# Adding the two chunks of the mixer's squares on VectorE before TensorE sums them over channels

### Which function is being tuned?

```python
y = ys.transpose(1, 0, 2, 3) + D[None, None, :, None] * xs
y = y.reshape(b, l, D_INNER)                       # D_INNER = 256
y = y * silu(z)
y = y * jax.lax.rsqrt(jnp.mean(y * y, axis=-1, keepdims=True) + EPS) * norm_w
return y @ out_proj_w.T
...
return x + _mamba2(x, ...)
```

### What does the change do?

A new VectorE function `sum_halves` adds the two chunks of squares of a pair of sequences in place. It is called for pair 0 ahead of `add_slots(e, 0)` and for pair 1 behind it, in the first three groups. TensorE waits for these sums and multiplies only the summed chunk with the ones, half as many products. Its `sum_squares(g)` moves from in front of `slot_up(e, 6, e_at)` to behind it. The last group is unchanged.

```diff
+            def sum_halves(g, p):
+
+                dve.wait_ge(s["y_sq_ready"], g * GP + p + 1)
+                at = pair_cols(p)
+                v.tensor_tensor(y_sq[:, 0, at], y_sq[:, 0, at], y_sq[:, 1, at], ALU.add).then_inc(s["y_sum_ready"], 1)
+
...
                     inverses(f, 1)
+                sum_halves(g, 0)
                 add_slots(e, 0)
+                sum_halves(g, 1)
                 if f >= 0:
                     scales_in(f, 1)
                     round_2(f, 0)
...
                 if p is None:
                     pe.wait_ge(s["y_g_ready"], (g + 1) * GP)
-                    pe.wait_ge(s["y_sq_ready"], (g + 1) * GP)
+                    pe.wait_ge(s["y_sum_ready"], (g + 1) * GP)
                     for b in range(GB):
-                        for j in range(JI):
-                            ins = mm(bank[5][:, b:b + 1], y_sq[:, j, b * L:(b + 1) * L], ones[:, 0:1],
-                                     start=(j == 0), stop=(j == JI - 1))
+                        ins = mm(bank[5][:, b:b + 1], y_sq[:, 0, b * L:(b + 1) * L], ones[:, 0:1],
+                                 start=True, stop=True)
...
                 out_proj(g, 0)
                 out_proj(g, 1)
+                slot_up(e, 6, e_at)
                 sum_squares(g)
-                slot_up(e, 6, e_at)
                 slot_down(e, 4, e_at)
```

More of the change, by code:

```diff
@@ L234, in build @@
             xr_psum x_tap_ready x_conv_ready x_ready bc_psum bc_ready z_psum z_ready xD_ready xs_T_psum x_dt_ready g_psum g_copied scan_done mix_ready
-            y_psum y_g_ready y_sq_ready ss_psum ms_ready yr_ready out_proj_psum r_grp_ready res_b2_ready
+            y_psum y_g_ready y_sq_ready y_sum_ready ss_psum ms_ready yr_ready out_proj_psum r_grp_ready res_b2_ready
             rT_psum rT_ready e_psum e_ready ssq1 rr1 q1_ready q1T_psum q1T_ready h_psum h_pre_ready h_act_ready
```

### What does the profiler show before the change?

One profiled execution on the slowest core, in us unless ns is written; L12 is line 12 of the kernel. 1 busy time (PEld: TensorE's weight loads), 2 busy tenths in 40 slices (PEclk: granted clock), 3 DMA queues, 4 the chain that ended last, 5 costly groups with the idle time before them and its releaser, 6 DMA issues.

```text
span 234.2 us, 5132 instructions
## 1 busy us (share of the span) xinstructions
PE 203.0 (87%) x1748; PEld 159.3 (68%) x1748; DVE 158.9 (68%) x408; ACT 146.2 (62%) x355; POOL 53.3 (23%) x81
## 2 busy tenths in 40 slices
PE   3486999989989998999999999999996997944663
PEld 2325899746868995478899845889993665831552
DVE  1769402347659224779998568899867789589982
ACT  1781439579924368899853679988345562478701
POOL 6103100953300122330104013302222200243300
PEclk9995899999999999999999999999997999995569
DMA  6995000003100000040000000500000000000003
GB/s 171 333 237 166 3 0 4 0 3 106 77 0 0 3 3 0 1 185 1 3 0 3 3 0 35 193 1 4 0 3 27 20 0 0 3 1 0 1 0 90
DMA packets 10248, 9.84 MB, mean 42 GB/s; under 512 B 2040, under 2 KB 8396, under 8 KB 9840
## 3 DMA queue, kind: packets, MB, share of 16 engines
q1 hardware_dynamic: 9514, 9.36, 12.4%
q0 software_dynamic: 48, 0.13, 0.2%
q10 hardware_dynamic: 662, 0.03, 0.2%
HBM read 8.44 MB, written 1.07 MB: 41 GB/s over the span
## 4 chain that ended last, share of the span: by engine, by line
PE 74%; DVE 13%; ACT 4%; issue 3%; DMA 3%; SPq 0%; POOL 0%; DVEq 0%
PE bank L1393 11%; PE bank L1362 7%; PE bank L1334 6%; PE bank L1336 5%; PE bank L1335 5%; PE bank L1519 3%; PE bank L1508 3%; PE bank L1465 3%; PE bank L1466 3%; PE bank L1467 3%; PE bank L1360 3%; PE bank L1609 2%; DMA x_tok<-in_x 2%; PE bank L1530 2%; DVE up_lo L796 2%
## 5 line engine op out<-in xcount | busy, mean ns | idle before, releaser
L526 ACT ACTIVATE hid<-bank,slot_bias 128x128 f32<-128x128 f32 x128 | 36.3, 375 | 23.3 <-PE bank L1336 17.2
L1393 PE MATMUL bank<-down,hid 128*128 x256 | 35.1, 281 | 0.0
L1334 PE MATMUL bank<-x_hi,up_hi 128*128 128x128 f16 (+1 forms) x144 | 30.8, 247 | 2.3 <-DVE up_lo L796 2.2
L1393 PEld LDWEIGHTS bank<-down,hid 128*128 128x128 f32 x256 | 31.1, 192 | 0.1
L1335 PE MATMUL bank<-x_lo,up_hi 128*128 128x128 f16 (+1 forms) x144 | 30.8, 247 | 0.0
L1336 PE MATMUL bank<-x_hi,up_lo 128*128 128x128 f16 (+1 forms) x144 | 30.6, 246 | 0.0
L1362 PE MATMUL bank<-down,hid_s 128*128 128x128 f32 x128 | 18.5, 288 | 0.0
L1334 PEld LDWEIGHTS bank<-x_hi,up_hi 128*128 (+1 forms) x144 | 14.9, 103 | 5.0 <-issue 4.2
L421 POOL TENSOR_TENSOR y_r<-y_ms,minus_half 128x4 f32<-128x4 f32 (+1 forms) x5 | 5.3, 1059 | 52.5 <-DVE y_ms L1058 52.5
L1362 PEld LDWEIGHTS bank<-down,hid_s 128*128 128x128 f32 x128 | 15.5, 191 | 1.9
L998 DVE SCALAR_TENSOR_TENSOR xbc<-bank,conv_w_sb,xbc 128x508 f32<-128x508 f32 (+2 forms) x24 | 16.3, 728 | 0.6 <-ACT xbc L580 0.5
(11 more groups left out here) (260 smaller groups left out, 492.3 us busy)
## 6 DMA issues: line engine op xcount, KB each, us to landing
dA_bc<-dA_dram SPq DMA_DIRECT2D x3, 1024.0 KB, 4.7
x_tok<-in_x SPq DMA_DIRECT2D x4, 256.0 KB, 4.3
up_nat<-in_L_cond_ew SPq DMA_DIRECT2D x1, 1024.0 KB, 7.9
out_dram<-y_out SPq DMA_DIRECT2D x3, 256.0 KB, 2.3
w_nat<-in_L_ffn_w SPq DMA_DIRECT2D x2, 256.0 KB, 3.5
in_nat<-in_L_attn_in_proj_w SPq DMA_DIRECT2D x1, 384.0 KB
up_nat<-in_L_cond_sw SPq DMA_DIRECT2D x1, 256.0 KB, 5.7
down<-in_L_cond_sw SPq DMA_DIRECT2D x1, 256.0 KB, 8.2
```

What stands on the lines that cost most here:

```text
L526: ins = act.activation(hid[:, u % 4, at], bank[u % 2][:, at], ACT.Gelu_apprx_tanh, bias=slot_bias[:, b, k, c:c + 1], scale=1.0 / (XS * WS))
L1334: mm(dst, w_hi, m_hi, start=True, stop=False)
L1393: ins = mm(dst, hid[:, u % 4, c * L:(c + 1) * L], down[:, bass.ds(e_at[u] + c * DM, DM)], start=(c == 0), stop=(c == HC - 1))
```

### How long did it take before?

| what | value |
|---|---|
| median of 3 runs | 238.78 us (238.11 to 242.51) |
| the profiled execution's own time | 235.88 us |
| its span | 234.2 us |
| TensorE busy (matmul) | 203.0 us, 87% |
| TensorE weight load busy | 159.3 us, 68% |
| VectorE busy | 158.9 us, 68% |
| ScalarE busy | 146.2 us, 62% |
| GpSimd busy | 53.3 us, 23% |
| chain that ended last: TensorE, VectorE, ScalarE | 74%, 13%, 4% |

### What did the forecast say?

The prediction took TensorE to set the pace in the three looping groups. Saving 0.84 us in each, 2.5 us in three, with VectorE's additions nearly all in idle time, gave 238.78 - 2.5 = 236.3 us, between 234.9 and 238.7.

### Did it help?

Change in run time: -1.2%.

| what | before | after |
|---|---|---|
| median of the runs on one chip | 237.75 us (6 runs) | 234.31 us (6 runs) |
| the profiled execution's own time | 235.88 us | 234.38 us |
| its span | 234.2 us | 232.6 us |

The ratio of after to before is 0.9879, with a 95% interval of 0.9833 to 0.9926: the changed kernel is 1.2% faster, between 0.7% and 1.7%, less than 2%. The ratio and its interval are formed without the executions that were over 1.5% above the fastest of their kernel (here 242.51 and 238.50 us); the ratio of the medians is another number, 0.9855. The median of 234.31 us lies 0.6 us under the low end of the predicted range.

What follows compares the result with a forecast made beforehand.

Steps and rivals of the forecast that it cites:

- The size of the passes: Sum over channels, three looping groups: 16 passes last 1.68 us, eight should last 0.84 us; gain 2.5 us in three.
- VectorE's additions: Two 128x256 additions on VectorE, about 0.35 us each; idle 0.63 us before the mean square swallows nearly all of 0.70 us.
- The order of handovers: Second addition ends near 122.3, TensorE reaches the sum about 122.8; residual's rows end near 126.7, before TensorE's transposes.
- The path to a slower kernel: VectorE holds the handover, its 0.70 us lands on the chain three times: about 240.9 us; slower by over 2% given 0.03.
- the last subtraction: Whole kernel: the three groups' gain reaches the end, 238.78 - 2.5 = 236.3 us.

### Why the mechanism was right and the number was not

**The main cause.** In each of the three groups that run through the loop, TensorE makes 8 passes instead of 16 in the sum of squares (a pass is a weight load and a matmul; a float32 product takes two), and TensorE is what the chain of waits follows there without a gap. The time from one group's step projection, its products with four output columns, to the next group's fell by 0.81, 0.80 and 0.81 us, 2.42 us together, out of a measured ratio of 0.9879 (0.9833 to 0.9926), which is 1.8 to 4.0 us of 237.75. Four kernels separate the parts. With the sum moved and nothing else, the three groups took 130.61 us (130.36 before) and the time was that of before (ratio 1.0001). With the additions and 8 passes but no move, they took 128.12 us and the ratio was 0.9873. With 8 passes and no additions (one chunk of squares left out) they took 127.95 us, against 127.94 us in the changed kernel. With additions and move but all 16 passes they were back at 130.64 us and a ratio of 1.0014. So the passes left out are the gain.

**The size of the passes.** The prediction took 0.84 us for eight passes, half of the 1.68 us that 16 took, and the sum of eight measured 0.84 us. Taking them away in the new place, behind the up projection, is worth more, 0.90 us in a group (130.64 - 127.94 = 2.70 us in three), and the move itself costs 0.08 us. The two nearly cancel, and 0.84 us times three, 2.5 us, came within 0.1 us of the 2.42 us in the trace. The reason given, that such a product is paid by its weight load and not by its single column, fits: each pass has a 128x128 weight and one output column, and passes followed each other at 0.84 / 8 = 0.105 us. The output projection's 16 passes, with float32 weights of the same size but 128 columns each, took 1.79 us, 0.112 us a pass: 128 times the columns cost 0.007 us more. The Trainium skill, in "TensorE: Matmul & The Clock Gate", section "LDWEIGHTS (loading the stationary operand)", gives the load as its columns divided by 1.2 in nanoseconds, which would be an estimate of 0.107 us for 128 columns. The distance from pass to pass, 0.105 us, agrees with it; the record of one such load doesn't, as it lasts 0.19 us here and overlaps the next.

**VectorE's additions.** The prediction took 0.35 us each, half of an operation twice as wide, and said that VectorE's idle time would swallow them. They took 0.40 and 0.41 us: half the elements aren't half the time (0.69 us for 512 elements a partition, 0.40 us for 256), so a part of the time doesn't shrink with the elements, by an estimate from these two about 0.12 us. It made no difference, as VectorE's 0.31 us of idle time before the adding of slots and 0.63 us before the mean square hold the 0.81 us. The Trainium skill, in "VectorE: DVE Perf Modes", section "The TRN2 errata — SBUF-src ops pay a fixed extra latency per instruction", gives a float32 addition of two tensors as (N + 151) / 0.96 ns, measured at N = 512 and 2048. An estimate by it is 0.42 us for N = 256 and 0.69 us for N = 512; the traces show 0.40 to 0.41 us, a little less, and 0.69 us (for a multiplication).

**The order of handovers.** The prediction had the second addition end before TensorE reached the sum, and had the residual's rows ready before the transposes. In the changed kernel's second group the addition ended 0.91 us before the sum began (122.08 and 122.99), and the rows 1.31 us before the transposes (126.75 and 128.06). The prediction looked for the moment at which TensorE "comes to the sum", and took the end of the block in front of it. TensorE starts to load the weights sooner: in the kernel before, 0.27 us ahead of the end of the output projection. In the changed kernel this makes no difference, as its first load starts at 122.78, 0.70 us behind the addition's end. With the additions and 8 passes but the sum left in its old place, the addition ended 0.24 us before the output projection did, the first weight load started only 0.12 us behind the addition, and the eight passes took 0.93 us instead of 0.84. That looks like a wait of 0.09 us for the addition, though no run separates it from another cause. So the move does some good, to get that wait out of the way: it was worth 0.06 us in a group (128.12 against 127.94 us for three). With 16 passes and no addition to wait for, it cost 0.08 us.

**The path to a slower kernel.** The prediction named VectorE as a possible holder of the handovers, with the additions landing on the chain three times, 240.9 us. With the additions left out the three groups took 127.95 us instead of 127.94, so this path carried nothing.

**The step that failed.** It is the base of the last subtraction. The prediction took 2.5 us from 238.78 us, the median of three runs from 238.11 to 242.51, which gave 236.28 us, and put its low end at 234.9 us. Those three runs were high. With three more, the median of the same kernel was 237.75 us, 1.03 us lower; from there the same subtraction gives 235.25 us, inside the range. In 27 later runs the median was 236.77 us and the lowest 235.42. The profiled execution, 235.88 us, stood beside the median and was given no weight, though 2.5 us less than it is 233.4 us, below the range. The base makes up 1.03 of the 1.97 us between 236.28 and the measured 234.31. The other 0.94 us is that the two medians of six runs lie 3.44 us apart instead of 2.5. The three groups in the traces account for 2.42 us of that, so the gain itself was sized rightly there, and no run shows where the rest comes from. That 236.77 - 2.5 meets the measured 234.31 almost exactly is luck, since these runs were made at another time than the changed kernel's. As a ratio the prediction said 236.3 / 238.78 = 0.990, which lies within the measured interval, and the outcome to which it gave a chance of 0.90, within 2%, is what came.

**What stays open.** The ratio's middle, 1.2%, is 2.9 us, and the groups account for 2.42 us. The interval holds both, so the runs don't say whether there is anything besides. The scatter has a pattern: the executions of one kernel fall into groups by their mean granted TensorE clock, and the higher clock isn't the faster one. Of the kernel before, 14 of 16 executions at 0.940 to 0.942 took 235.42 to 236.77 us (the other two 238.38 and 239.05), and four at 0.956 took 236.90 to 237.78 us. A median of few runs depends on which of them it catches. The kernel with the additions and 8 passes, not moved, was run in the same series; it lies 2.4 us lower between the medians of the executions at about 0.94 (236.01 and 233.64) and 2.7 us lower at about 0.955 (237.14 and 234.44), of three and two executions. Its groups are 2.24 us shorter.

The part ahead of the first step projection, in which none of these kernels differs, took 48.69 to 50.76 us in the profiled executions between 232.6 and 235.1 us. In the kernel before, the granted clock was 0.50 from 20 to 25 us and that part took 48.69 us; in the changed kernel the clock was 1.00 there and it took 49.68 us. So the fall of the clock isn't what makes it long, and what does isn't shown. Why 16 passes take 1.74 us behind the up projection and 1.68 us behind the output projection is seen and not explained either.

### What carries over to other kernels?

Where TensorE does many products with one output column, count the weight loads, not the columns: adding operands on an engine with idle time in that stretch takes loads off the chain one for one. Such an addition has to be done before TensorE starts to load the weights, here 0.27 us before the block in front ends, and not only before that block ends. Check the gain on the distance between two equal marks of the loop, which agreed within 0.03 us over three groups in two pairs of kernels with the same work on TensorE (130.61 and 130.64, 127.94 and 127.95 us), and not on busy time (1.0 us less here) or on the span (1.6 us less), neither of which showed the 2.42 us. Give a predicted time from a base that has been run often enough, or weigh the profiled execution's time with a short series; with a change of 1%, the base was the larger uncertainty.

### What did the runs show of the hardware that was not expected?

A pass with float32 weights of 128x128 costs nearly the same for one output column as for 128: 0.105 us in the sum (0.84 us for eight) and 0.112 us in the output projection (1.79 us for 16).

TensorE started the first weight load of the sum 0.27 us before the end of the output projection in all three groups of the kernel before. Where VectorE's addition ended 0.24 us before that end, the load started 0.11 to 0.12 us behind the addition, and the eight passes took 0.93 us instead of 0.84.

Exchanging two neighbouring blocks of TensorE, with equal work and no wait in the chain, changed a group by 0.08 us: the 16 passes took 1.74 us behind the up projection and 1.68 us behind the output projection.

The additions of 128x256 float32 on VectorE took 0.40 to 0.41 us where 128x512 took 0.69 us, so half the width saved two fifths of the time.
